# Graph attention on one core: a unit's transposes and output products placed in the next unit, row weights read from PSUM, half of the later one-hots made by ScalarE

**Profile.** How to read it: one execution, slowest core, us unless ns; L and a number is a source line. 1 busy time by engine, 2 the same in 40 slices (tenths; PEclk the granted TensorE clock), 3 DMA queues, 4 the chain that set the end, 5 groups by cost and what they waited for, 6 DMA issues and landing times. The chain is left out here.

```text
span 6462.4 us, 80362 instructions
## 1 busy us (share of the span) xinstructions
PE 4065.2 (63%) x15394; PEld 2714.8 (42%) x16105; DVE 2112.3 (33%) x6178; ACT 503.1 (8%) x1176; POOL 3072.8 (48%) x3154
## 2 busy tenths in 40 slices
PE   3666676666666666665666666666165655555678
PEld 2444444443444444443444444444044444444444
DVE  3222222222222222222333333333144544444563
ACT  1000000000000000000000000000001101101112
POOL 4555555555555555554544554443555455454300
PEclk8888887887887788877888888877577777676789
DMA  5222222223222222222222222223333333333221
GB/s 162 78 75 76 78 70 80 78 72 86 78 72 76 80 73 78 81 71 78 86 83 85 87 87 85 82 82 91 104 98 99 93 100 94 96 100 98 73 96 40
DMA packets 279473, 549.58 MB, mean 85 GB/s; under 512 B 103262, under 2 KB 172710, under 8 KB 275502
## 3 DMA queue, kind: packets, MB, share of 16 engines
q0 software_dynamic: 150528, 414.45, 22.8%
q10 hardware_dynamic: 65998, 75.34, 3.5%
q1 hardware_dynamic: 62848, 58.74, 3.0%
HBM read 490.73 MB, written 56.75 MB: 85 GB/s over the span
## 5 line engine op out<-in xcount | busy, mean ns | idle before, releaser
L582 POOL DMA_INDIRECT arena<-h_table,idx_v x2352 | 2236.1, 951 | 2199.9 <-SPq L602 1435.1
L689 PE MATMUL banks<-arena 128*128 x5856 | 1762.1, 442 | 1194.0 <-DVE arena L641 599.3
L689 PEld LDWEIGHTS banks<-arena 128*128 128x128 f32 x5856 | 1199.5, 216 | 1678.3 <-issue 1479.1
L641 DVE TENSOR_SCALAR arena<-iota_t,dst_e 128x128 f32<-128x128 f32 x2928 | 838.4, 304 | 2368.1 <-remote 1100.5
L1005 POOL DMA_INDIRECT arena<-vs_table,idx_v x784 | 833.3, 1063 | 798.0 <-SPq L1068 508.5
L1205 PE MATMUL banks<-arena 128*128 x1952 | 618.8, 473 | 310.9 <-DVE arena L1507 175.7
L1205 PEld LDWEIGHTS banks<-arena 128*128 128x128 f32 x1952 | 424.6, 228 | 501.7 <-issue 409.3
L692 PE MATMUL banks<-zeros 128*128 128x512 bf16 x1730 | 549.6, 415 | 57.4 <-issue 26.1
L793 ACT ACTIVATE lhs<-banks 128x512 f32<-128x512 f32 x147 | 87.8, 597 | 3739.2 <-PE banks L703 1608.4
L692 PEld LDWEIGHTS banks<-zeros 128*128 128x128 bf16 x2440 | 261.5, 107 | 278.4 <-issue 83.3
L1507 DVE TENSOR_TENSOR arena<-iota_t,dst_e 128x256 f32<-128x256 f32 x488 | 197.2, 423 | 398.1 <-remote 240.6
(11 more groups left out here) (239 smaller groups left out, 2541.4 us busy)
## 6 DMA issues: line engine op xcount, KB each, us to landing
arena<-h_table,idx_v POOLq DMA_INDIRECT x2352
arena<-dst_dram SPq DMA_DIRECT2D x14, 1792.0 KB, 6.5
arena<-vs_table,idx_v POOLq DMA_INDIRECT x784
h_table<-arena ACTq DMA_DIRECT2D x12, 1024.0 KB
tiles<-hln_dram ACTq DMA_DIRECT2D x64, 128.0 KB
hc_dram<-lhs ACTq DMA_DIRECT2D x64, 128.0 KB
tiles<-vs_table ACTq DMA_DIRECT2D x63, 128.0 KB
vs_table<-arena ACTq DMA_DIRECT2D x49, 132.0 KB, 1.8
```

The lines of the kernel that those rows point to most:

```text
L582: pool.indirect_dma_start(ring[:, s * BJ + j, 0:width], None, table, bass.IndirectOffsetOnAxis(idx_v[:, half, n * BJ + j:n * BJ + j + 1], ...
L641: dve.tensor_scalar(onehot[:, j, :], iota_t[:], dst_e[:, bass.ds(b * BJ + j, 1)], None, ALU.is_equal).then_inc(W["onehot_made"], 1)
L689: pe.matmul(agg[:, 0:D + 1], onehot[:, j, :], ring[:, (b % SLOTS) * BJ + j, 0:D + 1], start=False, stop=False).then_inc(W["onehot_used"], 1)
```

**Old kernel.**

| | before |
|---|---|
| median of 3 runs | 6465.4 us (6445.02 to 6501.88) |
| the profiled execution | 6464.35 us, span 6462.4 us |
| granted PE clock, mean over the span | 0.79 |
| PE busy | 4065.2 us (63%) |
| DVE busy | 2112.3 us (33%) |
| ACT busy | 503.1 us (8%) |
| POOL busy | 3072.8 us (48%) |
| 4800 to 5000 us: PE, DVE, ACT busy; clock | 123.76, 96.90, 18.78 us; 0.73 |
| 5400 to 5600 us: PE, DVE, ACT busy; clock | 119.65, 90.40, 20.17 us; 0.73 |

**Computes.**

```python
src = jnp.concatenate([edge_index[0], loops])
dst = jnp.concatenate([edge_index[1], loops])
alpha = jax.nn.leaky_relu(s[src] + s[dst], NEG_SLOPE)
m = jax.ops.segment_max(alpha, dst, num_segments=N)
e = jnp.exp(alpha - m[dst])
denom = jax.ops.segment_sum(e, dst, num_segments=N)
a = e / denom[dst]
msg = Vh[src] * a[:, :, None]
attn = jax.ops.segment_sum(msg, dst, num_segments=N).reshape(N, D_MODEL)
h = attn @ Wo + bo
h = x + h
h = _batch_norm(h, bn1_g, bn1_b)
h2 = jax.nn.relu(h @ W1 + b1) @ W2 + b2
h = _batch_norm(h + h2, bn2_g, bn2_b)
```

**Modification.** A unit's order is new. PE takes the transposes and products at the start of the next unit, behind the next batch's softmax part where a batch ends; ACT takes the copies that belong to them there too. In the softmax part ACT copies the scores (L1253) first and the run marks (L1248) later. DVE reads the row weights from the PSUM bank where PE's transposes put them. In a unit's first block DVE makes both pairs of one-hots; in each later block ACT makes the second pair, as Relu(1 - |node - end|), from a scratch tile. DVE's second compare of the next batch's score one-hots moves ahead of the scans, and W2 is loaded after the last unit.

```diff
 def weigh(k):                                       # PE
     t0, t1 = tiles_of_batch(pe, k)
-    pe.wait_ge(G["own_placed"], k + 1)
     if k + 1 < KS:
         pe.wait_ge(G["dst_taken"], len(CHUNKS) * (k + 2))
-    if k > 0:
-        pe.wait_ge(G["carry_made"], k)
     with pe.Fori(t0, t1 + 1) as t:
         u = t + k
-        b0, b1, _ = unit(pe, k, t)
+        b0, b1 = unit(pe, k, t)
+        turn(u)
+        products(u)
+        pe.wait_ge(G["own_placed"], k + 1)
+        if k > 0:
+            pe.wait_ge(G["carry_made"], k)
         pe.wait_ge(G["carry_zero"], u + 1)
         apart(pe)
         pe.matmul(agg[:, 0:RW], ident[:], carry, start=True, stop=False)
-        with pe.Fori(b0, b1 + 1) as b:
+        def sums_of(b, fresh):
             pe.wait_ge(G["rows_ready"], b + 1)
             for j in range(BJ):
-                if j % 2 == 0:
-                    pe.wait_ge(G["a_made"], (b + t) * BJ + (j + 3))
+                if j == 0:
+                    pe.wait_ge(G["a_made"], (b + t) * 2 + 3)
+                if j == 2 and fresh:
+                    pe.wait_ge(G["a_late"], b + 1)
+                elif j == 2:
+                    pe.wait_ge(G["a_first"], u + 1)
                 pe.matmul(agg[:, 0:RW], onehot_v[:, j, :], v_ring[...],
                           start=False, stop=False).then_inc(G["a_used"], 1)
+        sums_of(b0, False)
+        with pe.If(b0 < b1):
+            with pe.Fori(b0 + 1, b1 + 1) as b:
+                sums_of(b, True)
         pe.matmul(agg[:, 0:RW], zeros[:, 0:P], zeros[:, 0:RW], start=False, stop=True).then_inc(G["agg_done"], 1)
-        turn(u)
-        products(u)

 def softmax(k):                                     # ACT
-    if k > 0:
-        act.wait_ge(G["runs_made"], k)
-    for i in range(2):
-        act.activation(marks[...], run_marks[...], ACT.Copy).then_inc(G["marks_spread"], 1)
     ... the scores' columns and rows, the dots ...
+    if k > 0:
+        act.wait_ge(G["runs_made"], k)
+    for i in range(2):
+        act.activation(marks[...], run_marks[...], ACT.Copy).then_inc(G["marks_spread"], 1)

 def weigh(k):                                       # ACT
     with act.Fori(t0, t1 + 1) as t:
         u = t + k
-        own_load(u, t2)
-        act.wait_ge(G["attn_made"], u + 1)
+        b0, b1 = unit(act, k, t)
+        take_turned(u)
+        take_out(u, tile_out(act, u))
+        own_load(u, tile_out(act, u + 1))
+        act.wait_ge(G["attn_made"], u + 2)
         act.dma_start(x_tile..., v_rows[:, bass.ds(t, 1), 0:D]).then_inc(G["v_in"], 16)
+        act.wait_ge(G["base_moved"], u + 1)
+        apart(act)
+        with act.If(b0 < b1):
+            with act.Fori(b0 + 1, b1 + 1) as b:
+                act.wait_ge(G["a_late"], b)
+                apart(act)
+                for i in range(2):
+                    act.activation(far[:, i, :], iota_t[:], ACT.Abs, bias=dst_e[:, bass.ds(b * BJ + (i + 2), 1)],
+                                   scale=-1.0).then_inc(G["a_far"], 1)
+                act.wait_ge(G["a_far"], (b + 1) * 2)
+                act.wait_ge(G["a_used"], (b + t) * BJ + 4)
+                apart(act)
+                act.activation(onehot_v[:, 2:4, :], far, ACT.Relu, bias=1.0, scale=-1.0).then_inc(G["a_late"], 1)
         act.wait_ge(G["agg_done"], u + 1)
         apart(act)
         act.activation(sums, agg[:, 0:RW], ACT.Copy).then_inc(G["agg_taken"], 1)
         act.activation(carry, zeros[:, 0:RW], ACT.Copy).then_inc(G["carry_zero"], 1)
-        take_turned(u)
-        take_out(u, t2)

 def softmax(k):                                     # DVE
     if more:
         dst_onehots(k + 1, 0)
+        dst_onehots(k + 1, 1)
     ...
     link(dve.tensor_tensor(a_row, s_row, dots, ALU.add))
-    if more:
-        dst_onehots(k + 1, 1)

-def weighted(b, slot):                              # DVE
+def weighted(b, slot, s):
     v = v_ring[:, bass.ds(slot * BJ, BJ), 0:D].rearrange("p j (h c) -> p j h c", h=HEADS)
-    w = v_ring[:, bass.ds(slot * BJ, BJ), D:VS].rearrange("p j (h o) -> p j h o", o=1)
+    w = back_w[:, :, bass.ds(s * HEADS, HEADS)].rearrange("p j (h o) -> p j h o", o=1)
     dve.tensor_tensor(v, v, w.broadcast_to([P, BJ, HEADS, C]), ALU.mult).then_inc(G["rows_ready"], 1)

 with dve.Fori(t0, t1 + 1) as t:                     # DVE, weigh
-    src_onehots(t, b0)
+    src_onehots(t, b0, 0, "a_made", 2)
+    src_onehots(t, b0, 2, "a_first", 1)
     attention(u)
     with dve.If(b0 < b1):
         with dve.Fori(b0 + 1, b1 + 1) as b:
-            weighted(b, b - (k - k % 2) * BB)
-            src_onehots(t, b)
+            weighted(b, b - (k - k % 2) * BB, b - k * BB)
+            src_onehots(t, b, 0, "a_made", 2)
```

More of the change, by code:

```diff
@@ L59, in gnn_kernel @@
     UNITS = NT + KS - 1
+    OUTS = UNITS + 3
     COLS = NB * BJ
@@ L155, in gnn_kernel @@
         w_1 = place(KD * DF).rearrange("p (k d) -> p k d", k=KD)
+        far = arena[:, at_word[0]:at_word[0] + 2 * P].rearrange("p (j n) -> p j n", j=2)
         w_2 = place(KF * D).rearrange("p (k d) -> p k d", k=KF)
@@ L183, in gnn_kernel @@
         unit_table = sb("unit_table", [1, (KS + 1) * NT], I32)
+        out_tile = sb("out_tile", [1, OUTS], I32)
         run_marks = sb("run_marks", [1, 2, NB])
@@ L433, in per_batch @@
                 return a.rearrange("a (k t) -> a k t", t=1).broadcast_to([1, KS + 1, NT])
-            tile_no, b_from, b_to = per_tile(blocks_c[0:1, SLOTS:SLOTS + NT]), per_tile(row_f[0:1, 0:NT]), per_tile(row_f[0:1, 1:NT + 1])
-            t_from, t_before = per_batch(batch_f[:, 1:KS + 2]), per_batch(batch_f[:, 0:KS + 1])
-            lo, hi, two_back = (unit_f[0:1, i] for i in range(3))
+            b_from, b_to = per_tile(row_f[0:1, 0:NT]), per_tile(row_f[0:1, 1:NT + 1])
+            lo, hi = (unit_f[0:1, i] for i in range(2))
             link(dve.tensor_tensor(lo, b_from, per_batch(batch_first[:]), ALU.max))
             link(dve.scalar_tensor_tensor(hi, per_batch(batch_first[:]), float(BB - 1), b_to, ALU.add, ALU.min))
[L440 to L445, removed]
+            link(dve.scalar_tensor_tensor(unit_table[:].rearrange("a (k t) -> a k t", t=NT), hi, 256.0, lo, ALU.mult, ALU.add))
+            unit_no = blocks_c[0:1, SLOTS - 3:SLOTS - 3 + OUTS]
+            before = unit_f[0:1].rearrange("a i k t -> a (i k t)")[:, 0:OUTS * (KS - 1)].rearrange("a (u k) -> a u k", k=KS - 1)
+            link(dve.tensor_tensor(joined[:, 0:KS - 1], batch_f[:, 2:KS + 1], blocks_c[0:1, SLOTS + 1:SLOTS + KS], ALU.add))
+            link(dve.tensor_tensor(before, joined[:, 0:KS - 1].rearrange("a (u k) -> a u k", u=1).broadcast_to([1, OUTS, KS - 1]),
+                                   unit_no.rearrange("a (u k) -> a u k", k=1).broadcast_to([1, OUTS, KS - 1]), ALU.is_le))
+            link(dve.tensor_reduce(joined[:, KS:KS + OUTS], before, AX.X, ALU.add))
+            link(dve.tensor_tensor(joined[:, KS:KS + OUTS], unit_no, joined[:, KS:KS + OUTS], ALU.subtract))
+            link(dve.tensor_scalar(out_tile[:], joined[:, KS:KS + OUTS], 0.0, None, ALU.max))
             dve.wait_ge(ends_in, 64)
@@ L455, in batch_tables_vector @@
             assert step[0] == TABLES
-        TABLES = 38
+        TABLES = 39
         def batch_tables_scalar(act):
@@ L930, in gnn_kernel @@
             "edge_placed", "own_placed", "carry_made", "carry_zero",
-            "base_moved", "a_made", "a_used", "rows_ready", "agg_done", "agg_taken", "step", "attn_made",
+            "base_moved", "a_made", "a_first", "a_late", "a_far", "a_used", "rows_ready", "agg_done", "agg_taken", "step", "attn_made",
             "v_in", "hln_in", "turned", "lhs_made", "out_done", "h_made", "stored")}
@@ L937, in gnn_kernel @@
         late_in = sem("late_in")
+        w2_in = sem("w2_in")
         ROUND_DMAS = 16 * SLOTS * BJ
@@ L965, in unit, with tile_out @@
         def unit(eng, k, t):
[L967 to L972, removed]
+            both = eng.value_load(unit_table[0:1, bass.ds(t + k * NT, 1)], min_val=0, max_val=65535)
+            return within(eng, both % 256, k * BB, k * BB + BB - 1), within(eng, both // 256, k * BB, k * BB + BB - 1)
+        def tile_out(eng, u):
+            return eng.value_load(out_tile[0:1, bass.ds(u, 1)], min_val=0, max_val=NT - 1)
         def scores_of(c):
@@ L989, in stored_through @@
             both = sp.value_load(tile_span[0:1, t:t + 1], min_val=0, max_val=NB * NB - 1)
-            return (both // (NB * BB) + (t + 4)) * 16
+            return (both // (NB * BB) + (t + 5)) * 16
         def attend_gpsimd(pool):
@@ L1073, in attend_tensor @@
             pe.wait_ge(tables_made, TABLES)
-            for n, count in (("wide_used", 1), ("a_used", BJ), ("turned", 1), ("out_done", 1)):
+            for n, count in (("wide_used", 1), ("a_used", BJ), ("turned", 1), ("out_done", 1), ("attn_made", 1)):
                 pe.sem_inc(G[n], count)
@@ L1218, in attend_tensor @@
                 t_before = weigh(k)
[L1219 to L1222, removed]
+            for u in (UNITS, UNITS + 1):
+                turn(u)
```

(56 more changed lines are left out.)

**After the run.** Run time stayed within half a per cent, up by 0.47%.

The change makes the kernel slower, by a little: 6496.6 us (median of 27 runs) against 6464.1 us (27 runs) of the kernel before beside it, a ratio of 1.0047 with a 95% interval of 1.0033 to 1.0062.

A forecast was written before the change was run, and what follows sets the result against it. It took PE, with its DVE handshake, to set the weighing's pace, and batch ends to be serial. Net 64 us off there, and 91 off against 90 back inside units, gave 6400 us, range 6320 to 6490 us.

The forecast's parts named there:

- Inside the units I expect a draw: Weighing inside the units: 91 us off from dropped DVE compares against 90 us back from ACT's late second pair.
- PE and its handshake with DVE set the pace there: Weighing part: PE's sums busy 533.8 us, idle before for 276.3 us, 161.9 us of that for DVE's one-hots.
- the path is serial, and no engine has other work to cover it: Between batches: nothing covers the serial path, so the surest gain is there, net 64 us off.
- 6.0 us saved at each of 13 boundaries, 78 us, less 14 us at the starts, net 64 us: Batch ends: score copy follows at once, 78 us off; products before the next weighing cost 1 us each, 14 us.
- DVE drops one compare in each of 182 later visits, at 0.5 us a visit 91 us off: Later blocks: DVE drops a 0.42 us compare and need not make the second pair before scaling; 91 us off.
- ACT's late pair costs 1.8 us in about 50 units, 90 us: A unit's second block: ACT's pair, after copies, a store and two loads, comes 1.8 us later; 90 us back.
- The way to the other side: Unit starts: ACT's work on PE's path, late pair 3.5 us in 50 units, DVE gain nothing; 175 back, 64 off.

**Why the prediction was wrong.**

The forecast was 6400 us with a range of 6320 to 6490 us; the kernel took 6496.6 us, 0.47% more than before.

The words used below: a batch has a softmax part, a start (from the placed weights to PE's first sums), a weighing part, and a boundary (from the last copy of sums to the next batch's first scan). Sums of such parts are over batches 1 to 12 unless said otherwise; beside batches 13 and 14, the last two, no rows are gathered. A pair is two of a block's four one-hots, and the carry matmul is the one that begins a unit's sums.

**The main cause.** The change saves 50 us where a batch ends, and the weighing parts between those ends grow by more than that. The reason is the row gathers that POOL issues beside the weighing. While they are in flight PE's semaphores come late (in the kernel before only 605 of 976 came within 0.12 us of their matmul's end, and all 976 when the gathers were left out), and the waits for them take back what the new order saves. With the new order alone, all one-hots made by DVE, the kernel was 0.54% slower (0.17 to 0.91%) than the kernel before; with the gathers of batches 3 to 14 left out in both, the same order was 63 us faster (5939.6 against 6002.4 us). ACT's pair of one-hots is a second loss: it comes too late for a unit's second block. It cost 1.08% (6495.4 against 6423.3 us) when it was added alone to the kernel before, and 149 us on top of the order when the gathers were left out (6088.6 us). On top of the order with gathers in flight no cost of it can be seen in the times; that it is then hidden in the waits for late semaphores is my reading.

**The step that failed** is "Inside the units I expect a draw", with the premise that PE and its handshake with DVE set the pace there. It set 91 us off against 90 us back and put the gathers at nothing. The weighing parts of all batches grew by 73.5 us. The premise beside it, that at a batch's end "the path is serial, and no engine has other work to cover it", does not hold either: in the kernel before POOL was busy with gathers for 48.0 of the 86.9 us of the first 12 boundaries, and for 657 of the 1042 us of the weighing parts.

Point by point:

- *6.0 us saved at each of 13 boundaries, 78 us, less 14 us at the starts, net 64 us.* The mechanism was right and the size too large. The boundaries of batches 1 to 12 fell from 86.9 to 36.8 us, 4.2 us each. The 6.0 us came from a single batch end, and that boundary took 9.3 us where the mean was 7.2. The starts grew by 18.2 us, 1.5 us each for the 1 us estimated: the products now run there, and the granted clock of the starts is 0.50. Net 32 us in 12 batches. That the order without gathers was worth 63 us, near the forecast 64, is luck: only 26 us of it are boundaries less starts.
- *DVE drops one compare in each of 182 later visits, at 0.5 us a visit 91 us off.* This term is zero where it can be read. When DVE made the second block's pair and ACT only those from the third block on, the two batches without gathers took 53.4 and 48.3 us to weigh; with DVE making all of them, 53.2 and 48.6 us. In the last batch visits late in a unit followed each other every 1.88 us under ACT's pairs and every 2.25 us under DVE's, but the batches were not shorter for it.
- *ACT's late pair costs 1.8 us in about 50 units, 90 us.* The 1.8 us rest on a row that was misread. DVE scales the unit's second block at 5325.72 and then makes both of its pairs (the first line below). It scales the third block at 5332.47, and the compare that ended at 5335.05 (the second line) is that block's first pair.

```profile
5331.70 0.76 DVE L1507 TENSOR_TENSOR arena<-iota_t,dst_e 128x256 f32<-128x256 f32 x2 [4.75 <-remote]
5334.62 0.43 DVE L1507 TENSOR_TENSOR arena<-iota_t,dst_e 128x256 f32<-128x256 f32 x1 [0.85 <-issue]
```

  The second block's pairs were ready at 5332.46, so by the same working ACT's pair, at about 5336.86, would be 4.4 us late. That PE's wait at the second block looked at grew by just 1.8 us (2.56 us idle against 0.79 us) is luck. What was also left out is what follows the wait. The clock was at half speed for about 3 us after it, and a unit lost 2.35 us on average in the two batches without gathers. There are 56 such units, and with all gathers left out the pairs cost 134 us by the parts of the stage and 149 us by the medians.
- *"Inside the units I expect a draw."* It was a loss of 73.5 us in the weighing parts of the profiled execution, against 50.1 us from the boundaries. With 18.2 us from the starts of 12 batches and small rests (softmax parts, batch 13 and 14) the stage grew by 39.9 us, from 1555.9 to 1595.8 us.
- *The way to the other side: the late pair costs 3.5 us a unit, 6576 us.* It named ACT's fixed work as the danger, rightly, but not that the boundaries' gain could vanish.

Why the weighing takes back what the boundaries save is shown in part. With the order alone PE's idle time ahead of the carry matmul, which begins a unit's sums, rose from 73 to 251 us, its idle time ahead of the sums fell from 311 to 183 us, and the two together grew by 50 us, about what the weighing grew (41.6 us). Without gathers PE never idles ahead of the carry in this order. With gathers, ACT waits ahead of the carry for the semaphore of a unit's last sum, and PE waits for ACT. That this semaphore is hit more often (a wait over 1.8 us in 28 of 62 units, 14 before) since the transposes and products no longer stand between it and the next unit's branch is my reading, and no run isolates it. In the whole change the same two idle times grew by only 7 us together (384 to 391 us) while the weighing parts grew by 73.5 us, so how the loss is made up there stays open.

**What to carry to other kernels.**

Before a gain on a serial stretch is booked, ask what runs beside it and whether that work sets the pace of the next stretch; the quickest test is to leave that work out in the kernel before and in the changed one. Two batches in the trace of the kernel before had no gathers and took 50 to 55 us instead of 87, which was there to be read before the change was made. Before a time is read off a timeline, make sure which block each row belongs to, and read it at more than one place: one batch end gave 6.0 us where the mean was 4.2. Work handed to an idle engine should be ready before it is asked for: here, in the two batches without gathers, the handoff was free from the third block on and cost 2.35 us at the second, behind a unit's copies and loads.

**What the runs showed of the hardware.**

PE's semaphores come late while POOL gathers. Its matmul records keep their usual spacing. Gathers less than 1 us apart are counted here as one burst, from 4700 us on, and each of the 976 sums is paired with the next semaphore update, which gives too small a delay rather than too large a one. Then 33 of the change's 41 bursts of more than 4 gathers had an update more than 1 us late, and 9 of its 41 bursts of 4. Late updates often arrive together: in 30 of the 41 longer bursts two or more came within 3.5 us of the end of POOL's last gather, the first of them 2.4 us (median) after it. In the kernel before, four semaphores of four matmuls came at 5331.53, 5331.57, 5331.61 and 5331.66 us, although each such matmul takes 0.46 us at full clock. So it is the semaphores that are held back, at least in part, and not only the matmuls. The Trainium skill, "TensorE: Matmul & The Clock Gate", section "The cost: per-tile semaphore tail", says that increments by the matmuls of several tiles are written one after another, at about 26 ns each. The spacing here was 40 to 50 ns, and the delay before them several microseconds. The Trainium skill, "SBUF — State Buffer", section "SBUF: two separate sides", says that DMA and compute engines use separate ports and that PE waits on nobody there. No run here tests the ports, but the runs show that gathers slow what PE's semaphores release all the same: the kernel before took 6438.5 us with them and 6002.4 us without. What holds the semaphores back was not tried, nor whether the gathers slow the work in a second way beside it.
